# ScalarE takes the softmax normalization of an attention unit from GpSimd, as four copies with a per-partition scale

## The chip, the cores and the metric

The kernel runs on one core of a Trainium2 chip. The metric is the device time in microseconds of one execution. Engines are TensorE (PE in the profile, PEld for its weight loads), VectorE (DVE), ScalarE (ACT), GpSimd (POOL) and SyncE (SP), each with its own in-order instruction queue; they are ordered among each other by semaphores only.

## The reference

```python
x = L0_attn_x                                     # (4, 256, 256)
mod = (silu(c) @ wmod).reshape(4, 6, 1, 256)      # sa, ca, ga, sb, cb, gb
h = layernorm(x) * (1 + ca) + sa
x = x + ga * attn(h, Wq, Wk, Wv, Wo)
h = layernorm(x) * (1 + cb) + sb
x = x + gb * moe(h, ...)                          # 16 experts, top 4, and a shared expert

def attn(x, Wq, Wk, Wv, Wo):                      # 16 heads of 128, 4 kv heads, seq 256
    q, k, v = rope(x @ Wq), rope(x @ Wk), x @ Wv
    scores = einsum('bhqd,bhkd->bhqk', q, repeat(k, 4)) * 128 ** -0.5 + causal
    probs = softmax(scores, axis=-1)
    return einsum('bhqk,bhkd->bhqd', probs, repeat(v, 4)) @ Wo
```

All data is float32. The part that the change touches is the division by the row sum in the softmax.

## The kernel before, in words

The attention part goes over 4 batches (b) of 8 units (p), a unit being two heads. A head's 256 query rows are two blocks of 128 partitions. By the causal mask the first block has 128 columns of scores and the second has 256, so a unit's exponentials fill 2 x (128 + 256) = 768 columns of the tile `probs` (`prob[:, r]`, two buffers, r = p % 2). For unit u = 8 b + p the steps are:

- TensorE: `scores` (L535, L537) into PSUM banks; `prob_transposes` (L548), six 128x128 transposes of the normalized probabilities; `times_v` (L562, L564); `project_out` (L579); and ahead of use `project_k` (L493), `project_q` (L483), `project_v` (L522).
- VectorE: `maxima` (L1235, L1237), `pT_rest` (L1252: the low part of the transposed probabilities, as every matmul of weight runs in three passes over a high and a low part), `reciprocals` (L1245, L1246), `q_times_cos` (L1220), `k_times_cos` (L1227). In between stand `split_lo` (L1196) and `split_lo_part` (L1211) of weights that arrive, the gates' clamping (L1267 and on) and the router's small operations of the batch before (L1324 and on).
- ScalarE: `exps` (L963, L965) with the row sums by the accumulator, `pT_split` (L974, L975), `rotate_k` (L952, L953), `rotate_q` (L944, L945), `split_hi` (L909, L927), `split_hi_part` (L934), `o_split` (L982).
- GpSimd: `norm_probs` (L1686), one product of the 768 columns with the reciprocals, `k_rope` (L1674, L1679), `q_rope` (L1664, L1669), and for batches 2 and 3 the scatters of router rows (L1707).

All orders are written out by hand. In step p of a batch TensorE does scores(p + 1), prob_transposes(p), project_q(p + 3), project_out(p - 1), times_v(p); for p of 5 and 7 project_out comes ahead of project_q. ScalarE does pT_split(p), exps(p + 1), rotate_k for every second unit and rotate_q(p + 3), then parts of splits, then o_split(p). VectorE does maxima(p + 1), pT_rest(p), reciprocals(p + 1), q_times_cos(p + 3), then its other work. GpSimd does norm_probs(p + 1), k_rope, q_rope(p + 3).

The semaphores of the change are `exp_ok` (exps done), `rsum_ok` (reciprocals done, `norm_probs` waits for it) and `norm_ok` (normalized, `prob_transposes` waits for it, and so does the reciprocal that is to overwrite `rsum` two units later). `rsum` holds three numbers per head and row, since GpSimd's product goes over six column blocks of 128, and the second row block's reciprocal is written twice, for its two column blocks.

In this document a unit's p is the number of its transposes: the probabilities of the unit with number p are made in step p - 1.

After the attention, the shared expert runs from about 276 to 337 us, and then 47 tiles of routed experts.

Of the kernel before, what the change touches and what calls it, by code (L numbers as in the profile page):

```python
# [5 lines left out]
F32 = mybir.dt.float32  # L6
F32R = mybir.dt.float32r
BF16 = mybir.dt.bfloat16
ACT = mybir.ActivationFunctionType
ALU = mybir.AluOpType  # L10
AX_X = mybir.AxisListType.X

P = 128
# [4 lines left out]
UNITS = HEADS // 2  # L18
# [36 lines left out]
def build(nc, x_d, wq_d, wk_d, wv_d, wo_d, gate_d, up_d, down_d, c_d, wmod_d,  # L55
          cos_d, sin_d, ident_d, causal_d, select_d, out_d):
    with ExitStack() as ctx:
        def sb(name, shape, dt):
            return ctx.enter_context(nc.sbuf_tensor(name, shape, dt))
# [21 lines left out]
        neg_half = sb("neg_half", [P, BATCH + 1, NT], F32)  # L81
        nmax = sb("nmax", [P, 2, 2, 2], F32)
        sums = sb("sums", [P, 2, 2, 2], F32)
        rsum = sb("rsum", [P, 2, 2, 3], F32)
        rmax = sb("rmax", [P, NT], F32)
        rexp = sb("rexp", [P, NT, EXPERTS], F32)
        rtot = sb("rtot", [P, 2, NT], F32)
# [100 lines left out]
        prob = probs[:, :].rearrange("p (r n) -> p r n", r=2)  # L188
# [710 lines left out]
        def _(act):  # L899
# [38 lines left out]
            def rotate_q(b, p):  # L938

                u, r = UNITS * b + p, p % 2  # L940
                act.wait_ge(q_ok, u + 1)
                if not (b == 0 and p < 2):
                    act.wait_ge(q_add, u - 1)
                nc.scalar.activation(rot[0:64, r], q_ps[64:128, :, :], ACT.Copy)  # L944
                nc.scalar.activation(rot[64:128, r], q_ps[0:64, :, :], ACT.Copy).then_inc(q_rot, 1)  # L945
# [9 lines left out]
            def exps(b, p):  # L955
# [10 lines left out]
                                             accum_out=sums[:, r, j, 1:2])  # L966
                e.then_inc(exp_ok, 1)

            def pT_split(b, p):
                u = UNITS * b + p  # L970
                act.wait_ge(pT_ok, u + 1)
                if not (b == 0 and p == 0):
                    act.wait_ge(o_ok, u)
                nc.scalar.activation(pT[:, 0, 0:2 * SEQ], bank[4][:, :], ACT.Copy).then_inc(pT_hi, 1)  # L974
                nc.scalar.activation(pT[:, 0, 2 * SEQ:], bank[5][:, 0:2 * P], ACT.Copy).then_inc(pT_hi, 1)  # L975
# [44 lines left out]
            rotate_q(0, 1)  # L1020
            split_hi(3)
            exps(0, 0)
            rotate_q(0, 2)

            def batch(b, first, last):
                for p in range(UNITS):
                    if p == 0:
                        v_split(b, 0)
                    if not first and p == 3:
                        h_split(norm2(b - 1), b - 1)  # L1030
                    if last and p == UNITS - 1:
                        nc.scalar.preload_act_table(ACT.Silu)
                        silu_of(0)
                    pT_split(b, p)
                    if not first and p == 5:
                        router_exps(b - 1)
                    if first and p in (2, 6):
                        rows_copy({2: 0, 6: 2}[p])
                    if not last and p == 4:
                        h_split(norm1(b + 1), b + 1)  # L1040
                    if p < UNITS - 1:
                        exps(b, p + 1)
                    elif not last:
                        exps(b + 1, 0)
                    if not first and p == 6:
                        row_evict(b - 1, misc)
                    if p == 0:
                        v_split(b, 1)
                    ahead = p + LOOKAHEAD
                    if ahead < UNITS or not last:  # L1050
                        ab, ap = (b, ahead) if ahead < UNITS else (b + 1, ahead - UNITS)
                        if ap % 2 == 0:
                            rotate_k(ab, ap // 2)
                        rotate_q(ab, ap)
                    if last and p == UNITS - 1:
                        break
                    if first and p == 0:
                        split_hi(4)
                    if first and p == 1:
                        split_hi(5)  # L1060
                    if last and p in (4, 5):
                        split_hi(SHARED_AT + 2 * p - 8)
                        split_hi(SHARED_AT + 2 * p - 7)
                    for i, k in parts_in_unit(b, p, UNITS):
                        split_hi_part(i, k)
                    o_split(b, p)
                    if first and p in (4, 6):
                        rows_copy({4: 1, 6: 3}[p])
# [44 lines left out]
            b, p = BATCH - 1, UNITS - 1  # L1113
# [33 lines left out]
        def _(dve):  # L1147
# [92 lines left out]
            def reciprocals(b, p):  # L1240
                u, r = UNITS * b + p, p % 2
                dve.wait_ge(exp_ok, u + 1)
                if not (b == 0 and p < 2):
                    dve.wait_ge(norm_ok, u - 1)
                nc.vector.reciprocal(rsum[:, r, :, 0:1], sums[:, r, :, 0:1])  # L1245
                nc.vector.reciprocal(rsum[:, r, :, 1:3], sums[:, r, :, 1:2].to_broadcast([P, 2, 2])).then_inc(rsum_ok, 1)  # L1246

            def pT_rest(b, p):
                u = UNITS * b + p
# [324 lines left out]
            b = BATCH - 1  # L1574
# [69 lines left out]
        def _(pool):  # L1644
# [33 lines left out]
                    pool.wait_ge(s_ok, 2 * n - 2)  # L1678
                nc.gpsimd.tensor_tensor(kT[:, n % 2, :], krot, kcos, ALU.add).then_inc(k_add, 1)  # L1679

            def norm_probs(b, p):
                u, r = UNITS * b + p, p % 2
                pool.wait_ge(rsum_ok, u + 1)
                e = prob[:, r, :].rearrange("p (k n) -> p k n", k=6)
                by = rsum[:, r].rearrange("p h k -> p (h k)").unsqueeze(2).to_broadcast([P, 6, P])
                nc.gpsimd.tensor_tensor(e, e, by, ALU.mult).then_inc(norm_ok, 1)  # L1686

            def add_x(b):
                pool.wait_ge(y_read, b + 1)
                nc.gpsimd.tensor_tensor(xs[:, b], xs[:, b], ybuf[:, :, :], ALU.add).then_inc(x1_ok, 1)  # L1690
# [45 lines left out]
            q_rope(0, 0)  # L1736
            k_rope(0, 1)
            q_rope(0, 1)
            norm_probs(0, 0)
            q_rope(0, 2)  # L1740

            def batch(b, first, last):
                for p in range(UNITS):
                    if not first and p == 1:
                        add_x(b - 1)
                    if first and p in (1, 3, 5, 6):
                        gate_diagonals({1: 0, 3: 1, 5: 2, 6: 3}[p])
                    if p < UNITS - 1:
                        norm_probs(b, p + 1)
                    elif not last:  # L1750
                        norm_probs(b + 1, 0)
                    ahead = p + LOOKAHEAD
                    if ahead < UNITS or not last:
                        ab, ap = (b, ahead) if ahead < UNITS else (b + 1, ahead - UNITS)
                        if ap % 2 == 0:
                            k_rope(ab, ap // 2)
                        if not first and p == 1:
                            power(stats2(b - 1), OF_NORM2)
                        q_rope(ab, ap)
                    if first and p == 2:  # L1760
                        power(1, slice(1, BATCH))
                    if b >= 2 and p >= 1:
                        scatter(b - 2, (p - 1) // TOP_K, (p - 1) % TOP_K)
                    if b >= 2 and p == UNITS - 1:
                        scatter(b - 2, p // TOP_K, p % TOP_K)
                    if last and p >= 4:
                        split_lo(SHARED_AT + p - 4)
# [91 lines left out]
```

## Time and profile before

| | |
|---|---|
| median of 3 runs | 472.06 us (470.22 to 475.82) |
| profiled execution | 472.1 us, its span 470.3 us |
| mean granted TensorE clock | 0.968 of full speed |
| TensorE busy | 411.4 us, 87% of the span |
| VectorE busy | 306.8 us, 65% |
| GpSimd busy | 304.1 us, 65% |
| ScalarE busy | 269.3 us, 57% |

The span runs from the first to the last instruction of the profiled execution. An engine is busy while an instruction of it is in work; waiting on a semaphore isn't counted. The shares are averages over the whole kernel, whose attention part takes the first 280 us or so.

### The profile page before, as it was taken

The page shows a single profiled execution, that of the slowest core. Times are in us where ns is not written, and L with a number is a line of the kernel's source. Part 1 is how long each engine was busy: PE and PEld are TensorE (multiplying, and loading weights), DVE is VectorE, ACT ScalarE, POOL GpSimd, SP SyncE. Part 2 cuts the span into 40 slices and gives each one's busy share as a digit, 9 for nine tenths or more (in the row PEclk, how much of TensorE's full clock was granted, in tenths as well). Part 3 has the DMA queues.
Part 4 walks back from the last instruction along what each step waited for, and adds up shares of the span by engine and source line. Part 5 has one row for each costly group of instructions (what it writes and reads, how often), then busy time and mean ns, then how long its engine had stood idle before and what let it go on. Part 6 is the DMA issues. An engine that isn't in the chain of part 4 may idle for free.

```text
span 470.3 us, 9075 instructions
## 1 busy us (share of the span) xinstructions
PE 411.4 (87%) x2545; PEld 362.9 (77%) x2545; DVE 306.8 (65%) x1041; ACT 269.3 (57%) x759; POOL 304.1 (65%) x247
## 2 busy tenths in 40 slices
PE   3798799999989887999999999999998999999600
PEld 3586688889977775887878888888887899999500
DVE  3557685557766888757678563587897666666326
ACT  2546657677766646675756872553587565656300
POOL 1475677658746646878668985367467777777713
PEclk9989989999999999999999999999999999999955
DMA  7591089999930001000000223355778788887684
GB/s 240 209 339 39 0 260 346 340 338 341 338 100 23 1 22 24 24 26 14 37 1 24 80 82 101 99 162 157 219 212 165 119 134 126 135 127 109 68 233 136
DMA packets 55449, 65.31 MB, mean 139 GB/s; under 512 B 3561, under 2 KB 48745, under 8 KB 55401
## 3 DMA queue, kind: packets, MB, share of 16 engines
q1 hardware_dynamic: 47096, 54.04, 37.7%
q0 software_dynamic: 8304, 10.69, 14.0%
q8 instruction: 23, 0.38, 0.3%
q14 instruction: 26, 0.20, 0.2%
HBM read 29.09 MB, written 35.62 MB: 138 GB/s over the span
## 4 chain that ended last, share of the span: by engine, by line
PE 51%; DVE 19%; ACT 12%; issue 8%; DMA 5%; POOL 3%; SPq 1%; ACTq 0%; DVEq 0%; POOLq 0%
PE bank L676 9%; PE bank L700 7%; PE bank L642 7%; PE bank L579 5%; PE bank L653 4%; PE bank L483 4%; ACT probs L965 3%; ACT work L945 3%; PE bank L522 2%; DMA sums<-out_of,ids 2%; PE bank L688 2%; ACT work L944 2%; PE bank L662 2%; DVE work L1220 2%; ACT probs L963 2%
## 5 line engine op out<-in xcount | busy, mean ns | idle before, releaser
L1721 POOL DMA_INDIRECT sums<-out_of,ids x47 | 77.8, 1655 | 27.9 <-ACT out_of L1107 20.4
L1686 POOL TENSOR_TENSOR probs<-probs,rsum 128x768 f32<-128x768 f32 x32 | 47.1, 1471 | 66.4 <-DVE rsum L1246 66.3
L579 PE MATMUL bank<-wo,oT 128*128 128x256 f32 x256 | 60.8, 380 | 0.0
L676 PE MATMUL bank<-w_all,xT 128*128 x282 | 56.8, 337 | 1.8 <-ACT w_all L927 0.7
L579 PEld LDWEIGHTS bank<-wo,oT 128*128 128x128 f32 x256 | 46.6, 190 | 5.5
L483 PE MATMUL bank<-hT,wq 128*128 128x256 f32 x360 | 49.9, 288 | 0.3 <-DVE work L1220 0.2
L676 PEld LDWEIGHTS bank<-w_all,xT 128*128 128x128 f32 x282 | 44.2, 188 | 4.2 <-issue 3.8
L483 PEld LDWEIGHTS bank<-hT,wq 128*128 128x128 f32 x360 | 45.1, 190 | 2.1 <-DVE work L1220 0.8
L1669 POOL TENSOR_TENSOR qT<-work 128x512 f32<-128x512 f32 x32 | 44.3, 1384 | 2.5
L700 PE MATMUL bank<-w_all,aT 88*128 x282 | 45.1, 296 | 0.0
L1664 POOL TENSOR_TENSOR work<-work,sinT 128x512 f32<-128x512 f32 x32 | 43.5, 1358 | 1.5 <-ACT work L945 1.5
L963 ACT ACTIVATE probs<-bank,nmax 128x128 f32<-128x128 f32 x64 | 23.6, 369 | 34.9 <-DVE nmax L1237 34.6
L1707 POOL DMA_INDIRECT x_rows<-row,slot_of x32 | 32.4, 1012 | 13.2 <-issue 7.1
L1220 DVE TENSOR_TENSOR work<-bank,cosT 128x512 f32<-128x512 f32 x32 | 22.1, 691 | 27.6 <-ACT work L945 27.6
L562 PE MATMUL bank<-pT,v 128*128 128x512 f32 x96 | 31.1, 432 | 9.4 <-DVE pT L1252 8.0
L700 PEld LDWEIGHTS bank<-w_all,aT 88*128 88x128 f32 x282 | 36.4, 190 | 0.5 <-issue 0.5
L642 PE MATMUL bank<-hT,sgu 128*128 128x512 f32 x132 | 34.9, 407 | 0.0
L537 PE MATMUL bank<-kT,qT 128*128 128x256 f32 x128 | 34.1, 390 | 0.0
L1252 DVE TENSOR_TENSOR pT<-bank,pT 128x512 fp32r<-128x512 f32 x64 | 32.4, 547 | 0.3 <-ACT pT L974 0.2
L974 ACT ACTIVATE pT<-bank 128x512 fp32r<-128x512 f32 x32 | 19.1, 598 | 22.1 <-PE bank L548 21.8
L965 ACT ACTIVATE probs<-bank,nmax 128x256 f32<-128x256 f32 x64 | 30.6, 478 | 0.0
L548 PEld LDWEIGHTS bank<-ident,probs 128*128 128x128 f32 x192 | 22.9, 145 | 9.2 <-POOL probs L1686 6.7
(199 smaller groups left out, 978.1 us busy)
## 6 DMA issues: line engine op xcount, KB each, us to landing
x_rows<-blank SPq DMA_DIRECT2D x4, 4968.0 KB, 36.2
x_of_tile<-x_rows SPq DMA_DIRECT2D x47, 138.0 KB, 2.5
raw<-gate_up_dram SPq DMA_DIRECT2D x10, 512.0 KB
sums<-blank SPq DMA_DIRECT2D x3, 1152.0 KB, 8.1
summed<-sums SPq DMA_DIRECT2D x12, 256.0 KB, 5.3
raw<-down_dram SPq DMA_DIRECT2D x8, 352.0 KB
raw<-wq_dram SPq DMA_DIRECT2D x4, 512.0 KB
wo<-wo_dram SPq DMA_DIRECT2D x4, 512.0 KB, 8.4
```

Of the source, the lines that this page charges most:

```text
L483: mm = nc.tensor.matmul(q_ps[:, j, :], wq[:, ws, c, (2 * p + j) * HD:(2 * p + j + 1) * HD], hT[:, xsel, c, b * SEQ:(b + 1) * SEQ], start=( ...
L537: mm = nc.tensor.matmul(s1_ps[:, j, :], qT[:, r, j, P:SEQ], kT[:, g % 2, :], start=True, stop=True, skip_group_check=True)
L579: mm = nc.tensor.matmul(y_ps[:, t, :], oT[:, j, t * P:(t + 1) * P], wo[:, 2 * p + j, :], start=(p == 0 and j == 0 and t == 0), stop=(p == ...
L642: mm = nc.tensor.matmul(ps[:, :], sgu[:, n, ws, kc, i, :], hT[:, xsel, kc, half * HALF:(half + 1) * HALF], start=(k == 0), stop=(k == 3 * ...
L676: mm = nc.tensor.matmul(gu_ps[t % 2], xT[:, t % 2, xsel, kc, :], w_gu[:, e, ws, kc, :, :].rearrange("p e g n -> p (e g) n"), start=(k == 0 ...
L700: mm = nc.tensor.matmul(yt_ps[t % 2], aT[0:HALF_INNER, t % 2, as_, k, :], w_dn[0:HALF_INNER, e, ws, k, :].rearrange("p e n -> p (e n)"), s ...
L963: nc.scalar.activation(prob[:, r, at:at + P], s0_ps[:, j, :], ACT.Exp, bias=nmax[:, r, 0, j:j + 1], scale=-1.0, accum_out=sums[:, r, j, 0:1])
L965: e = nc.scalar.activation(prob[:, r, at + P:at + 3 * P], s1_ps[:, j, :], ACT.Exp, bias=nmax[:, r, 1, j:j + 1], scale=-1.0, accum_out=sums ...
L1664: nc.gpsimd.tensor_tensor(rot[:, r], rot[:, r], sinT[:, :].unsqueeze(1).to_broadcast([P, 2, SEQ]), ALU.mult).then_inc(q_sin, 1)
L1669: nc.gpsimd.tensor_tensor(qT[:, r], rot[:, r], qcos[:, r], ALU.add).then_inc(q_add, 1)
L1686: nc.gpsimd.tensor_tensor(e, e, by, ALU.mult).then_inc(norm_ok, 1)
L1721: nc.gpsimd.indirect_dma_start(sums_d[t % SUMS][:, :], bass.IndirectOffsetOnAxis(ids[:, t % IDS:t % IDS + 1], 0), out_of[:, t % 4, :], Non ...
```

## The change

`norm_probs` moves from GpSimd to ScalarE. There it is four activations of type Copy, one for each head and row block, each reading and writing 128 or 256 columns in place with the row's reciprocal as a per-partition scale. In ScalarE's order it stands behind rotate_q of the same step and ahead of the splits and o_split. The two reciprocals of a unit become one, and `rsum` loses the doubled column. GpSimd's queue has its ropes, scatters and other work as before, without the product.

```diff
-        rsum = sb("rsum", [P, 2, 2, 3], F32)
+        rsum = sb("rsum", [P, 2, 2, 2], F32)
...
+            def norm_probs(b, p):
+                u, r = UNITS * b + p, p % 2
+                act.wait_ge(rsum_ok, u + 1)
+                for j in range(2):
+                    for n, cols in enumerate((slice(3 * j * P, (3 * j + 1) * P), slice((3 * j + 1) * P, 3 * (j + 1) * P))):
+                        i = nc.scalar.activation(prob[:, r, cols], prob[:, r, cols], ACT.Copy, scale=rsum[:, r, j, n:n + 1])
+                i.then_inc(norm_ok, 1)
...
             exps(0, 0)
+            norm_probs(0, 0)
             rotate_q(0, 2)
...
                         rotate_q(ab, ap)
                     if last and p == UNITS - 1:
                         break
+                    if p < UNITS - 1:
+                        norm_probs(b, p + 1)
+                    else:
+                        norm_probs(b + 1, 0)
                     if first and p == 0:
                         split_hi(4)
...
-                nc.vector.reciprocal(rsum[:, r, :, 0:1], sums[:, r, :, 0:1])
-                nc.vector.reciprocal(rsum[:, r, :, 1:3], sums[:, r, :, 1:2].to_broadcast([P, 2, 2])).then_inc(rsum_ok, 1)
+                nc.vector.reciprocal(rsum[:, r, :, :], sums[:, r, :, :]).then_inc(rsum_ok, 1)
...
-            def norm_probs(b, p):
-                u, r = UNITS * b + p, p % 2
-                pool.wait_ge(rsum_ok, u + 1)
-                e = prob[:, r, :].rearrange("p (k n) -> p k n", k=6)
-                by = rsum[:, r].rearrange("p h k -> p (h k)").unsqueeze(2).to_broadcast([P, 6, P])
-                nc.gpsimd.tensor_tensor(e, e, by, ALU.mult).then_inc(norm_ok, 1)
...
-            norm_probs(0, 0)
...
-                    if p < UNITS - 1:
-                        norm_probs(b, p + 1)
-                    elif not last:
-                        norm_probs(b + 1, 0)
```

## Rows read from the trace of the kernel before

**Rows 1.** Windows: length; busy PE, PEld, DVE, ACT, POOL; clock; DMA share; GB/s.

```profile
86.00:150.00 64.00, 61.26 (x391) 54.72 (x390) 41.56 (x138) 44.48 (x134) 41.30 (x35) 1.00 0.83 252
...
213.00:276.00 63.00, 59.62 (x371) 51.39 (x370) 46.08 (x161) 42.24 (x126) 49.85 (x43) 1.00 0.11 38
276.00:337.00 61.00, 61.00 (x294) 50.52 (x293) 38.34 (x121) 27.33 (x57) 32.51 (x29) 1.00 0.45 133
```

**Rows 2.** The chain that ended last, by engine.

```profile
PE 51%; DVE 19%; ACT 12%; issue 8%; DMA 5%; POOL 3%; SPq 1%; ACTq 0%; DVEq 0%; POOLq 0%
```

**Rows 3.** Waits of TensorE from 26 to 282 us: total, times, longest.

```profile
PE bank L562 <- DVE pT L1252: 8.0, 7, 2.4
PE bank L548 <- POOL probs L1686: 1.5, 6, 0.4
PE bank L493 <- DVE place L1368: 1.5, 2, 1.0
PE bank L562 <- DVE v L1257: 1.4, 1, 1.4
```

**Rows 4.** Timeline of a unit, batch 2, p = 2: start, duration, instruction.

```profile
179.65 0.16 DVE L1246 RECIPROCAL rsum<-sums 128x4 f32<-128x4 f32 x1
...
179.88 1.47 POOL L1686 TENSOR_TENSOR probs<-probs,rsum 128x768 f32<-128x768 f32 x1 [4.38 <-DVE rsum L1246]
...
180.31 1.03 PE L537 MATMUL bank<-kT,qT 128*128 128x256 f32 x4
...
180.96 0.59 ACT L945 ACTIVATE work<-bank 64x512 f32<-64x512 f32 x1
...
181.41 0.88 PE L548 MATMUL bank<-ident,probs 128*128 128x128 f32 x6
```

**Rows 5.** Groups of instructions: busy us, mean ns, idle time before them.

```profile
L965 ACT ACTIVATE probs<-bank,nmax 128x256 f32<-128x256 f32 x64 | 30.6, 478 | 0.0
L963 ACT ACTIVATE probs<-bank,nmax 128x128 f32<-128x128 f32 x64 | 23.6, 369 | 34.9 <-DVE nmax L1237 34.6
...
L927 ACT ACTIVATE w_all<-raw 128x256 fp32r<-128x256 f32 x4 | 1.4, 406 | 0.0
...
L927 ACT ACTIVATE w_all<-raw 128x128 fp32r<-128x128 f32 x3 | 0.9, 299 | 0.0
...
L1686 POOL TENSOR_TENSOR probs<-probs,rsum 128x768 f32<-128x768 f32 x32 | 47.1, 1471 | 66.4 <-DVE rsum L1246 66.3
```

**Rows 6.** Timeline, batch 2: rotate_q's end and the transposes, p = 4 and 7.

```profile
196.86 0.59 ACT L945 ACTIVATE work<-bank 64x512 f32<-64x512 f32 x1
...
197.62 0.82 PE L548 MATMUL bank<-ident,probs 128*128 128x128 f32 x6
...
218.62 0.59 ACT L945 ACTIVATE work<-bank 64x512 f32<-64x512 f32 x1
...
219.38 0.88 PE L548 MATMUL bank<-ident,probs 128*128 128x128 f32 x6
```

**Rows 7.** Timeline of VectorE and GpSimd, 40 to 43 us.

```profile
40.30 1.23 DVE L1196 TENSOR_TENSOR wq<-raw,wq 128x1024 fp32r<-128x1024 f32 x1 [0.39 <-ACT wq L909]
40.34 2.33 POOL L1664 TENSOR_TENSOR work<-work,sinT 128x512 f32<-128x512 f32 x1
...
41.79 0.92 DVE L1267 TENSOR_SCALAR gate_sign<-gate_cols 128x16 f32<-128x16 f32 x1
42.74 0.17 DVE L1269 TENSOR_SCALAR gate_sign<-gate_sign 128x16 f32<-128x16 f32 x1
```

**Rows 8.** Timeline of VectorE and GpSimd, 144 to 148 us.

```profile
144.31 1.61 DVE L1324 TENSOR_SCALAR probs<-rexp,rtot 128x16 f32<-128x16 f32 x2
...
145.96 1.30 POOL L1669 TENSOR_TENSOR qT<-work 128x512 f32<-128x512 f32 x1
146.31 1.31 DVE L1211 TENSOR_TENSOR w_all<-raw,w_all 128x320 fp32r<-128x320 f32 x1
```

**Rows 9.** Busy time and granted clock (third number from the end), 58 to 59 us.

```profile
58.00:59.00 1.00, 1.00 (x6) 0.91 (x5) 0.37 (x1) 0.97 (x2) 1.00 (x1) 0.50 0.00 0
```

## The prediction

> **What bounds the kernel now.** I read the stretches first, then the chain, the waits of TensorE, and single units of the timeline. Each batch of eight attention units keeps TensorE busy for 60 of some 64 us, while GpSimd, whose work the change lightens, is busy 41 to 50 us of it and ScalarE, which gets the work, 42 to 44 [rows 1]. The chain that ended last lies on TensorE for half the span; GpSimd holds 3% of it [rows 2]. So GpSimd is no bound by its load. What counts is when one unit's probabilities are ready, against the moment at which TensorE wants to transpose them. The waits of TensorE in the attention part are few: 1.5 us before the transposes for GpSimd's product, against 8.0 us before times_v for VectorE's pT_rest and 1.5, 1.4, 1.4, 1.0 and 0.8 us for other results of VectorE (14 us in all, in six groups of this view, of which the three largest are shown) [rows 3]. What there is to win on the handover itself is that 1.5 us at most.
>
> A unit, told by the one of batch 2 with p = 2, whose reciprocals end at 179.81: GpSimd multiplies from 179.88 to 181.35, and the transposes start at 181.41, just when the scores of the next unit end, at 181.34 [rows 4]. GpSimd's product and TensorE's own work arrive together, with no slack. Meanwhile ScalarE does rotate_k and rotate_q, until 181.55 [rows 4]. GpSimd stood idle 66.3 us in all until reciprocals came [rows 5]: it normally starts the product at once.
>
> **Part 1: four copies on ScalarE.** No row of before shows a Copy with a per-partition scale, so its cost is bounded. The nearest Copies without one, SBUF to SBUF, take 299 ns for 128x128 and 406 for 128x256 [rows 5], and instructions of ScalarE follow each other some 0.1 us before the one ahead has ended (seen wherever two of them stand back to back in the timeline). Four give 2 x (0.299 + 0.406) - 3 x 0.1 = 1.1 us. The other bound is the Exp of the same two shapes, which has a per-partition bias and an accumulator: 369 and 478 ns, 1.69 for four with no overlap [rows 5]. With the overlap it is 1.4. I take 1.5: the Exp is nearest in shape and in having a pointer operand, and these copies read SBUF and not PSUM. So 32 x 1.5 = 48 us go to ScalarE; 42 to 44 busy us a batch become 54 to 56 of 64. That is no bound by load, but no longer loose. The Trainium skill (ScalarE: Activation LUTs, What ACT_TABLE_LOAD costs) says that each per-partition pointer operand adds about 93 ns to an ACTIVATE, and gives 186 ns + 0.833 ns a column without one; an estimate by it is 1.48 us for the four, and 1.1 if the pointer were free. The traces here can't part the pointer from the accumulator.
>
> **Part 2: where they stand.** ScalarE gets to norm_probs only after rotate_k and rotate_q. In the unit of rows 4 the probabilities are ready at 181.55 + 1.5 + 0.05 (a semaphore, as between 181.35 and 181.41) = 183.1, and TensorE, which began at 181.41, is 1.7 us late. The same sum, the end of rotate_q + 1.55 less the start of the transposes, gives by the unit's number p in its batch: for p = 2 this 1.7 (three batches; in batch 1 nothing); for p = 4, 197.45 + 1.55 - 197.62 = 1.4 [rows 6] (all four, 1.0 to 1.7); for p = 7, 219.21 + 1.55 - 219.38 = 1.4 [rows 6] (two); for p = 5 and 6, where project_q stands later in TensorE's order, 0.9 and 0.6 (three each). For p = 0, 1 and 3 it is zero or less: there TensorE has a projection of k or v in between, or GpSimd was itself late. Sum 5.1 + 5.5 + 2.8 + 2.7 + 1.8 = 17.9 us of lateness, in 15 units.
>
> Behind norm_probs on ScalarE are queued split_hi(4), split_hi(5), the expert parts, o_split and pT_split. o_split has room: its reader project_out stands behind the transposes, which wait anyway, and pT_split needs the transposes. The two split_hi have none: VectorE waited for ScalarE's copy ahead of split_lo, until 40.30 [rows 7] and again 10 us later, with maxima behind it on VectorE and TensorE behind maxima. Each comes 1.5 later: 3.0 us. The expert parts are read by VectorE three units later and cost nothing. SyncE's loads wait for both splits of the piece four before; the change issues and moves no DMA.
>
> TensorE's later waits for VectorE absorb part of this, because VectorE's chain doesn't run through norm_probs. I went unit by unit, carrying the delay of TensorE and that of exps. Batch 0: 4.9 late + 3.0, less the 1.7 that the longest wait for pT (2.4 [rows 3]) swallows, less 0.3 of slack: 5.9. Batch 1: 3.9 late, less waits of 0.6, 1.0, 1.0 and 0.9 behind them: 0.4. Batch 2: 6.0 less 3.2: 2.8. Batch 3: 3.1 less 1.8: 1.3. Sum +10.4 us, so 10.5 are absorbed. From 276 to 337 us TensorE is busy 61.0 of 61 [rows 1], and all of that only shifts.
>
> **Part 3: GpSimd loses 47.1 us** [rows 5]. No load of GpSimd is waited for, but small VectorE operations stand while GpSimd works: a 128x16 operation took 0.92 us from 41.79, and the next one like it 0.17, beside a GpSimd rope of 2.33 us that ended at 42.67 [rows 7]. Such bursts lie ahead of maxima on VectorE and hold it: two 128x16 operations took 1.61 us from 144.31, then split_lo 1.31 until 147.62, when GpSimd had ended its rope at 147.26; maxima goes after that [rows 8]. Without the product a rope starts when rotate_k or rotate_q has ended: in that unit about 142.2 in place of 143.1, so 0.9 us earlier. Units without rotate_k give 0 to 0.65, or 1.2 where the reciprocals came late. Twelve units have such a burst, and by 0.8 each VectorE would be some 10 us earlier, which takes the sum of part 2 to about +0.5. The bounds of this relief are then 0 and 10. I take 6: GpSimd's remaining operations of 1.3 us still meet VectorE's, and TensorE collects only what it waits for. The Trainium skill (SBUF — State Buffer, Who interferes with whom) says that GpSimd and a VectorE instruction with two SBUF inputs or in a two-port mode exclude each other for the whole instruction. The 0.92 beside 0.17 us agrees.
>
> **Part 4: one reciprocal for two.** It saves 0.1 us at most (the second lasts 0.16 and overlaps the first [rows 4]) while ScalarE is in rotate_q, whose end comes later than the reciprocals': nothing.
>
> **Sum.** 472.1 (the profiled execution: 470.3 of span and 1.8 around it, equal to the median of 472.06) + 17.9 + 3.0 - 10.5 - 6.0 = 476.5, that is +0.9%.
>
> **The rivals.** (1) Slower: no relief. GpSimd's ropes only shift, VectorE's bursts meet them as before, and each late transpose counts: 472.1 + 10.4 = 482.5. For it: ScalarE's queue becomes stiff, 56 of 64 us. Against: the bursts end just after GpSimd does. It holds if VectorE's small operations keep their lengths. (2) Faster: VectorE's bursts come free of GpSimd altogether. TensorE's 14 us of waits for VectorE go; of the lateness only p = 4 to 6, where mostly no burst is ahead, stays, 5.5 + 2.7 + 1.8 = 10, less 3 for the exps that come earlier: 472.1 - 14 + 7 = 465. Against it: two ropes of 1.3 us a unit remain. (3) The copies cost 1.1: 0.4 less for each of 15 late units and each of the two splits, 6.8, of which some 4 aren't already absorbed: 472.5, no change.
>
> **How the numbers follow.** A measurement of this kernel can tell about 1% from no change. The forecast gets 0.50: 473 to 480, two thirds of it within 1% (up to 476.8). Rival 1 gets 0.25, slower; rival 2 0.13, faster; rival 3 0.12, within 1%. That makes faster 0.13, within 1% 0.45, slower 0.42. The range takes in rival 1 up to 483 and half the way to rival 2, 468; the forecast's own is 473 to 480.
>
> **What would show it.** In the profile after: four ACTIVATEs a unit of about 390 and 500 ns on the new line; TensorE waiting before its transposes for ScalarE's probs, some 15 times and 10 to 18 us, in place of 1.5; its 8.0 us before times_v down to some 4; VectorE's 128x16 operations shorter; GpSimd idle before the ropes until ScalarE's work ends. The prediction is wrong if the copies leave the bounds of 1.1 and 1.7 us, if TensorE doesn't wait at the transposes for p = 2 and 4, or if TensorE's clock changes. It was granted 0.50 from 58 to 59 us and up to 61 [rows 9], after the wait of 2.4 us; one more such fall of some 3.4 us costs up to 1.7, one less gives back as much at most.

## The result, and the profile after

The kernel after takes 475.09 us in the median of 20 runs (470.13 to 479.23), the kernel before 471.14 us in 20 runs (467.67 to 475.82). The ratio is 1.0074, with a 95% interval of 1.0042 to 1.0106: 3.5 us slower, where the prediction had 0.9% and 4.4 us. (The ratio, here and below, leaves out executions in a slower state, which are more than 1.5% above the fastest of the same kernel, so it isn't quite the ratio of the two medians.) The profiled execution of the change has a span of 472.8 us against 470.3.

The page after: busy shares, the chain, and two groups.

```profile
PE 409.8 (87%) x2545; PEld 362.8 (77%) x2545; DVE 298.0 (63%) x1009; ACT 311.9 (66%) x887; POOL 254.5 (54%) x215
...
PE 48%; ACT 19%; DVE 15%; issue 8%; DMA 6%; POOL 2%; SPq 1%; ACTq 0%; DVEq 0%; POOLq 0%
...
L1676 POOL TENSOR_TENSOR work<-work,sinT 128x512 f32<-128x512 f32 x32 | 40.9, 1279 | 61.4 <-ACT work L945 61.4
```

GpSimd lost 50 of 304 us, ScalarE gained 43 of 269. The chain [rows 2] has moved from 12% to 19% on ScalarE, and VectorE's part fell from 19 to 15%. GpSimd's idle time of 66 us, which stood before the product [rows 5], now stands before the ropes and ends when rotate_q (L945) does. VectorE is busy 8.8 us less (298.0 against 306.8). The merged reciprocals are at most 4.7 of that (10.3 us in 64 before, 5.6 in 32 after); a run below, which puts GpSimd's load back and changes nothing else, puts 5.9 us of it on GpSimd.

The waits of TensorE after, from 26 to 282 us (total, times, longest), which answer to [rows 3]:

```profile
PE bank L548 <- ACT probs L974: 17.7, 16, 1.8
PE bank L562 <- DVE v L1269: 1.4, 1, 1.4
PE bank L493 <- DVE wq L1209: 1.3, 1, 1.3
PE bank L562 <- DVE pT L1264: 1.2, 3, 0.8
```

The wait before the transposes went from 1.5 to 17.7 us, the one before times_v from 8.0 to 1.2. These two rows alone would make 9.4 us, not 3.5. Over all waits of this stretch TensorE stands 23.5 us in place of 17.4, since several small ones went too. So most of the change is that TensorE waits in another place, and the rows don't close the sum to the microsecond. All of the net loss lies in the attention: the last transposes start at 283.17 in place of 280.30, the first matmul of the routed experts (L676) at 340.3 in place of 337.4.

The same unit as in [rows 4], after:

```profile
179.60 0.18 DVE L1258 RECIPROCAL rsum<-sums 128x4 f32<-128x4 f32 x1 [0.91 <-ACT probs L965]
...
180.34 1.03 PE L537 MATMUL bank<-kT,qT 128*128 128x256 f32 x4
...
180.99 0.59 ACT L945 ACTIVATE work<-bank 64x512 f32<-64x512 f32 x1
...
181.60 1.49 ACT L974 ACTIVATE probs<-probs,rsum 128x128 f32<-128x128 f32 x4
...
183.15 0.87 PE L548 MATMUL bank<-ident,probs 128*128 128x128 f32 x6 [1.78 <-ACT probs L974]
```

The reciprocal is done at 179.78, and ScalarE, in rotate_q until 181.58, makes it wait 1.8 us. The four copies take 1.49 together, the transposes start at 183.15. The prediction had 183.1 and 1.7 us of waiting.

VectorE after, at the place of [rows 7]:

```profile
38.33 1.29 POOL L1676 TENSOR_TENSOR work<-work,sinT 128x512 f32<-128x512 f32 x1 [6.14 <-ACT work L945]
39.69 1.27 POOL L1681 TENSOR_TENSOR qT<-work 128x512 f32<-128x512 f32 x1
40.75 1.30 DVE L1209 TENSOR_TENSOR wq<-raw,wq 128x1024 fp32r<-128x1024 f32 x1 [1.78 <-ACT wq L909]
...
42.31 0.17 DVE L1279 TENSOR_SCALAR gate_sign<-gate_cols 128x16 f32<-128x16 f32 x1
```

Both steps of the prediction stand in these four rows. VectorE waits 1.78 us for ScalarE's split_hi, where it waited 0.39 [rows 7]: the copies stand ahead of it on ScalarE. But GpSimd's ropes have ended at 40.96, and the small operation on 128x16 takes 0.17 us, not 0.92. The maxima that follow start at 43.06 in place of 44.24. This one operation is no clean proof of the relief: the kernel without any normalization (below) still has it at 0.91, beside a rope, and three operations on 128x2 of VectorE became longer in the kernel after (0.84 us in the mean, 0.17 before). Which small operation meets a rope changes with the timing; the sum over VectorE is what counts.

The groups after, which answer to [rows 5]: the copies took 396 and 495 ns, and hardly ever waited for a reciprocal.

```profile
L974 ACT ACTIVATE probs<-probs,rsum 128x256 f32<-128x256 f32 x64 | 31.7, 495 | 0.0
...
L974 ACT ACTIVATE probs<-probs,rsum 128x128 f32<-128x128 f32 x64 | 25.3, 396 | 1.2 <-DVE rsum L1258 0.5
```

### The profile page after: what moved, and what is told of

Read it like the earlier page. It is cut to its first block, busy times and chain, and to the rows that moved or that the text cites. A ratio compares the mean times of both kernels' runs of the same rounds, so it can differ in the third digit from the quotient of the medians.

```text
span 472.8 us, 9139 instructions
## 1 busy us (share of the span) xinstructions
PE 409.8 (87%) x2545; PEld 362.8 (77%) x2545; DVE 298.0 (63%) x1009; ACT 311.9 (66%) x887; POOL 254.5 (54%) x215
## 4 chain that ended last, share of the span: by engine, by line
PE 48%; ACT 19%; DVE 15%; issue 8%; DMA 6%; POOL 2%; SPq 1%; ACTq 0%; DVEq 0%; POOLq 0%
PE bank L676 7%; PE bank L642 6%; PE bank L700 6%; PE bank L579 5%; PE bank L653 4%; ACT probs L974 4%; ACT probs L965 3%; DMA sums<-out_of,ids 3%; PE bank L483 3%; ACT work L944 3%; PE bank L548 3%; ACT probs L963 2%; ACT work L945 2%; PE bank L522 2%; PE bank L688 2%
## 5 line engine op out<-in xcount | busy, mean ns | idle before, releaser
L1726 POOL DMA_INDIRECT sums<-out_of,ids x47 | 76.3, 1624 | 29.0 <-ACT out_of L1120 17.5
L1676 POOL TENSOR_TENSOR work<-work,sinT 128x512 f32<-128x512 f32 x32 | 40.9, 1279 | 61.4 <-ACT work L945 61.4
L579 PE MATMUL bank<-wo,oT 128*128 128x256 f32 x256 | 62.4, 387 | 0.5 <-ACT oT L990 0.5
L676 PE MATMUL bank<-w_all,xT 128*128 x282 | 56.7, 336 | 1.7 <-issue 0.6
L974 ACT ACTIVATE probs<-probs,rsum 128x128 f32<-128x128 f32 (+1 forms) x128 | 47.8, 445 | 1.2 <-DVE rsum L1258 0.5
L676 PEld LDWEIGHTS bank<-w_all,xT 128*128 128x128 f32 x282 | 44.1, 188 | 4.1 <-issue 4.0
L548 PE MATMUL bank<-ident,probs 128*128 128x128 f32 x192 | 27.5, 280 | 17.8 <-ACT probs L974 17.7
L548 PEld LDWEIGHTS bank<-ident,probs 128*128 128x128 f32 x192 | 21.8, 142 | 26.9 <-ACT probs L974 25.2
L1686 POOL TENSOR_TENSOR kwork<-kwork,sinT 128x256 f32<-128x256 f32 x16 | 12.7, 793 | 54.3 <-ACT kwork L953 54.3
L537 PE MATMUL bank<-kT,qT 128*128 128x256 f32 x128 | 33.1, 381 | 0.0
```

The lines of the kernel that those rows point to most:

```text
L537: mm = nc.tensor.matmul(s1_ps[:, j, :], qT[:, r, j, P:SEQ], kT[:, g % 2, :], start=True, stop=True, skip_group_check=True)
L548: tr = nc.tensor.transpose(dst, prob[:, r, at:at + P], ident[:, :])
L579: mm = nc.tensor.matmul(y_ps[:, t, :], oT[:, j, t * P:(t + 1) * P], wo[:, 2 * p + j, :], start=(p == 0 and j == 0 and t == 0), stop=(p == ...
L676: mm = nc.tensor.matmul(gu_ps[t % 2], xT[:, t % 2, xsel, kc, :], w_gu[:, e, ws, kc, :, :].rearrange("p e g n -> p (e g) n"), start=(k == 0 ...
L974: i = nc.scalar.activation(prob[:, r, cols], prob[:, r, cols], ACT.Copy, scale=rsum[:, r, j, n:n + 1])
L1676: nc.gpsimd.tensor_tensor(rot[:, r], rot[:, r], sinT[:, :].unsqueeze(1).to_broadcast([P, 2, SEQ]), ALU.mult).then_inc(q_sin, 1)
```

## The experiments

Twelve kernels were timed in three groups, each beside the kernel before, which had medians of 469.8 to 470.4 us in them.

### GpSimd's load alone: nobody normalizes, and GpSimd does a spare product

`e1_no_norm` takes the product away and gives it to nobody. It leaves out the division by the sums, so its output isn't the reference's:

```diff
-                pe.wait_ge(norm_ok, u + 1)
+                pe.wait_ge(rsum_ok, u + 1)
...
-            norm_probs on ScalarE, and its calls
```

> The kernel after without norm_probs: nobody multiplies by the reciprocals, and the transposes wait for the reciprocals alone. Left out: the division of the probabilities by their sums. It shows what taking the product off GpSimd gives by itself. My theory (relief of some 6 us on VectorE's bursts, and 1.5 us of handover): TensorE doesn't wait before its transposes, its waits before times_v fall to some 4 us, ratio to before 0.984 (464 us). If GpSimd's load matters to nobody (rival 1): only the handover goes, 0.997. If VectorE's bursts come free of GpSimd altogether (rival 2): 14 us or more, 0.968 or less.

Measured: 464.79 us, ratio 0.9885 (0.9839 to 0.9931): 5.4 us faster than before. TensorE's largest waits in it:

```profile
PE bank L562 <- DVE pT L1250: 4.0, 4, 1.8
PE bank L612 <- issue: 1.6, 2, 0.8
PE bank L493 <- DVE place L1366: 1.4, 2, 0.9
```

No wait before the transposes, and 4.0 in place of 8.0 us before times_v, as expected. The gain is 2 us less than the 7.5 that I gave, relief and handover together, though the interval (3.2 to 7.6 us) just holds the 7.5. Rival 1, no relief, would have given 0.997 and falls; so does rival 2, at 0.968.

`e2_spare_product` is the kernel after with a product of the same size put back on GpSimd:

```diff
+            def spare_product(b, p):
+                u = UNITS * b + p
+                pool.wait_ge(rsum_ok, u + 1)
+                if u:
+                    pool.wait_ge(spare_ok, u)
+                e = ident[:, :].unsqueeze(1).to_broadcast([P, 6, P])
+                nc.gpsimd.tensor_tensor(spare[:, :].rearrange("p (k n) -> p k n", k=6), e, e, ALU.mult).then_inc(spare_ok, 1)
```

> The kernel after, and GpSimd does a product of the same 128x768 elements at norm_probs' old place in its order, behind the same wait for the reciprocals, from a constant tile into a tile that nobody reads. It puts GpSimd's load back and leaves the handover on ScalarE. My theory (the change's +3.5 us are 9.5 of lateness less 6 of relief): ratio to before 1.020 (481 us), VectorE's small operations long again. Rival 1 (no relief): the same as the kernel after, 1.007. Rival 2 (relief 10 or more): 1.03.

Measured: 479.19 us, ratio 1.0217 (1.0164 to 1.0271), where 1.020 was expected. Its product costs GpSimd what norm_probs did, and the waits of TensorE are:

```profile
L1701 POOL TENSOR_TENSOR spare<-ident 128x768 f32<-128x768 f32 x32 | 46.9, 1467 | 72.8 <-DVE rsum L1260 72.7
```

```profile
PE bank L550 <- ACT probs L976: 18.2, 16, 1.8
PE bank L564 <- DVE pT L1266: 4.4, 5, 1.8
PE bank L495 <- DVE wq L1211: 2.2, 1, 2.2
```

The busy shares:

```profile
PE 408.3 (86%) x2545; PEld 361.1 (76%) x2545; DVE 303.9 (64%) x1009; ACT 312.1 (65%) x887; POOL 301.0 (63%) x247
```

The lateness is the same as in the kernel after (18.2 against 17.7). The wait before times_v is at 4.4 us, between the 8.0 before and the 1.2 after: about half of that fall comes with the late transposes, the other half with the relief. VectorE, which does the same work in this kernel and in the kernel after, is busy 303.9 against 298.0 us, and the router's operations on 128x16 take 811 ns in the mean, 510 in the kernel after and 879 before. TensorE waits for a rope of GpSimd only once, for 0.8 us, in both kernels and before. So the relief reaches TensorE by VectorE and not by ropes that are ready earlier. The difference to the kernel after, 1.0217 against 1.0074 or 6.7 us, is what GpSimd's idle time is worth here. The two intervals don't overlap, but they leave some 3 us to either side.

### ScalarE's load alone, and the length of the copies

`e6_spare_copies` is the kernel before, GpSimd normalizing, with four copies of the same kind on ScalarE at the place of the change (in every unit but the first), from constants into a tile that nobody reads:

```diff
+            def spare_copies(b, p):
+                ...
+                for j in range(2):
+                    at = 3 * j * P
+                    nc.scalar.activation(spare[:, at:at + P], ident[:, :], ACT.Copy, scale=ident[:, 0:1])
+                    i = nc.scalar.activation(spare[:, at + P:at + 3 * P], mask[:, :], ACT.Copy, scale=ident[:, 0:1])
```

> The kernel before, whose GpSimd still normalizes, and ScalarE does four Copies of the same sizes with a per-partition scale from constant tiles into a tile that nobody reads, at the place that norm_probs takes in the change. It is the load of ScalarE without the handover. My theory: the transposes don't wait for ScalarE; only the two early split_hi come 1.5 us later each, ratio 1.006 (475 us). If the change costs time because ScalarE's queue as such is too full: 1.015 or more, as much as the change with its relief undone.

Measured: 478.21 us, ratio 1.0199 (1.0138 to 1.0260). I expected 1.006; it is the other theory's number. The waits of TensorE:

```profile
PE bank L564 <- DVE pT L1269: 8.3, 6, 2.4
PE bank L581 <- ACT oT L995: 2.9, 5, 1.2
PE bank L537 <- ACT probs L967: 2.3, 3, 1.1
...
PE bank L550 <- POOL probs L1703: 1.3, 6, 0.3
```

The transposes start on time (1.3 us of waits, as before), and still the median is as high as that of the change with its relief undone (1.0217). TensorE now waits for oT (project_out behind o_split) and for the exps, which it hardly did before. ScalarE waits only 3.9 us for the transposes ahead of pT_split, against 21.8 before: it comes late to its own work. So a good part of the cost of the 1.5 us doesn't need the transposes to be late: exps, the rotations, the copies, o_split and pT_split stand in one row.

Not all of the 2.0% is that row, though. TensorE's granted clock differs: the six executions of this kernel had a mean of 0.952 to 0.968 each, those of the kernel before beside it 0.962 to 0.970. The two at 0.965 and 0.968 took 475.87 and 475.48 us; the kernel before took 468.9 to 472.0, median 470.3, in its seven at 0.965 to 0.968. That is 5.4 us or 1.1% at a like clock. The other four, at 0.952 to 0.963, took 477.4 to 482.5 us. The change with its relief undone ran at 0.963 to 0.974, no lower than the kernel before, and lost its 10.2 us there. So the load of ScalarE without the handover is about half of that cost at a like clock, and the rest needs late transposes; why the clock was granted lower here stays open. In the profiled execution TensorE ran at half its clock for some 3.4 us twice, from 157 and from 181 us; the one of the kernel before has such falls at 30 and 57 us.

`e4_no_pointer` is the kernel after without `scale=rsum[...]`; it leaves out the division too.

> The kernel after, its four copies without the per-partition scale. Left out: the division of the probabilities by their sums. Theory (the copies' length decides the lateness): they take 0.30 and 0.41 us in place of 0.396 and 0.495, four 1.1 in place of 1.5; 0.4 less in each of 16 late units and before two splits, some absorbed: 4 us, ratio to before 0.999. If the lateness comes from the place in the queue and the waits behind swallow such small differences: 1.005.

Measured: 471.53 us, ratio 1.0035 (0.9993 to 1.0076), between the two theories, 0.999 and 1.005, with an interval that holds the second and ends just short of the first. The copies took 302 and 402 ns, so the per-partition operand costs 0.09 us each:

```profile
L974 ACT ACTIVATE probs<-probs 128x256 f32<-128x256 f32 x64 | 25.7, 402 | 0.0
...
L974 ACT ACTIVATE probs<-probs 128x128 f32<-128x128 f32 x64 | 19.4, 302 | 1.2 <-DVE rsum L1258 0.5
```

The wait before the transposes fell from 17.7 to 12.2 us in 13 units: 5.5 us, for 16 x 0.4 = 6.4. The three units with p = 6, 0.45 late in the kernel after, are now in time; in two others the wait stayed as it was. By the medians of the ratios 1.8 us of it reached the end, but the intervals of the two kernels overlap, so that even this isn't sure. The length of the copies (rival 3) is worth little. By the Trainium skill (ScalarE: Activation LUTs, What ACT_TABLE_LOAD costs) a pointer operand adds about 93 ns; these rows agree, with 94 and 93.

### The place of the copies, and of the two splits

`e3_norm_first` puts norm_probs ahead of rotate_k and rotate_q:

```diff
                     if p == 0:
                         v_split(b, 1)
+                    if p < UNITS - 1:
+                        norm_probs(b, p + 1)
+                    elif not last:
+                        norm_probs(b + 1, 0)
                     ...
                         rotate_q(ab, ap)
-                    (the same call, here)
```

> The kernel after with norm_probs ahead of rotate_k and rotate_q on ScalarE (in the first unit of a batch behind v_split), so that the probabilities are ready some 1.8 us after exps, as GpSimd had them, and rotate_q comes 1.8 us later. If the late transposes are what costs (my prediction): TensorE's 17.7 us before the transposes go, VectorE's bursts behind rotate_q come later and bring back some waits for pT; ratio to before 0.993 (467 us). If it is ScalarE's time in the row of work from exps to pT_split, wherever the copies stand in it, as the spare copies on the kernel before suggest (1.020): 1.005 or more, with new waits of TensorE for exps, oT or q.

Measured: 510.74 us, ratio 1.0886 (1.0843 to 1.0928). The first theory falls. The second, 1.005 or more with new waits for q, has the sign and the place, but nobody expected this size. The first waits of TensorE, then those of VectorE, and one of ScalarE:

```profile
PE bank L562 <- DVE pT L1264: 12.2, 8, 3.1
PE bank L483 <- DVE work L1233: 8.1, 8, 1.9
PE bank L493 <- DVE hbuf L1197: 4.5, 3, 1.8
```

```profile
DVE work L1233 <- ACT work L945: 49.5, 27, 2.9
DVE kwork L1240 <- ACT kwork L953: 30.6, 13, 2.4
```

```profile
ACT probs L974 <- DVE rsum L1258: 11.1, 28, 0.9
```

The wait before the transposes is gone, as expected, but VectorE waits 80 us for the rotations, 38 in the kernel after (28.3 and 9.8). Besides the copies themselves, ScalarE now stands 11.1 us for the reciprocals (0.5 in the kernel after, where rotate_q covers them), with the rotations behind. The rotation is the head of the loop that closes over q_times_cos, VectorE's burst, maxima and exps, and the size of the loss says that there is next to no slack in it. The granted clock is lower too (0.950 to 0.958). Where the diff put the copies, behind the rotations, is the better place on ScalarE, though it doesn't have 1.5 us of slack.

`e5_split_first` puts split_hi(4) and split_hi(5) ahead of norm_probs, in the two steps where they stand.

> The kernel after with split_hi(4) and split_hi(5) ahead of norm_probs in the first two steps. My prediction put 3.0 us on these two waits of VectorE for ScalarE. Theory: 1.5 us come back for each, less a little for transposes that are 1.06 us later still in two units: 2.5 us, ratio to before 1.002. If the relief of GpSimd had already covered them: same as the kernel after, 1.007.

Measured: 473.10 us, ratio 1.0087 (1.0045 to 1.0129): no gain over the kernel after. Waits before the transposes were 18.4 us in 17 units, one more than after, up to 2.2 us. The two splits cost VectorE 1.4 us each in the kernel after (0.39 to 1.78, and the same again ten us later), and with them first nothing comes back in the end; the expected 1.002 lies below the interval. Whether the relief covers them or the copies, now 1.06 us later, take it back, this run doesn't tell.

### Which units lose

`e9_p013_on_act` has ScalarE normalize the units with p = 0, 1 and 3, GpSimd the others, and `e10_rest_on_act` is the complement:

```diff
+ON_ACT = (0, 1, 3)          # e10_rest_on_act: (2, 4, 5, 6, 7)
...
+                if p not in ON_ACT:     # ScalarE's norm_probs
+                    return
...
+                if p in ON_ACT:         # GpSimd's norm_probs
+                    return
```

> The kernel before, but for the units with p = 0, 1 and 3 the four copies are on ScalarE, at the place of the change; the other five units of a batch stay with GpSimd. These are the units for which my prediction found no lateness, with relief ahead of eight of their bursts, and they include one of the two split_hi. Theory (the ledger by units holds): ratio to before 0.991 (466 us), TensorE without a wait for ScalarE's probs. If ScalarE's load costs wherever it stands: three eighths of the change, 1.003, or more without the relief.

> The complement: p = 2, 4, 5, 6 and 7 on ScalarE, p = 0, 1 and 3 with GpSimd as before. All of the lateness, the other split_hi and the smaller part of the relief. Theory: TensorE waits 15 to 18 us before its transposes as in the kernel after, ratio to before 1.016 (478 us); with e9 it adds up to the change's 1.007. If load alone counts: five eighths, 1.005.

Measured: 467.68 us, ratio 0.9974 (0.9943 to 1.0005), and 476.50 us, ratio 1.0148 (1.0110 to 1.0186). TensorE's first waits in the one and in the other:

```profile
PE bank L563 <- DVE pT L1268: 3.8, 5, 1.0
PE bank L494 <- DVE place L1384: 1.5, 2, 1.0
...
PE bank L549 <- ACT probs L977: 1.0, 1, 1.0
```

```profile
PE bank L549 <- ACT probs L977: 18.0, 16, 1.8
PE bank L563 <- DVE pT L1268: 5.1, 5, 1.8
```

The complement has all of the waits that the prediction foresaw, 18.0 us in 16. Of p = 0, 1 and 3 one unit is late after all, p = 3 of batch 0, by 1.0 us; it is late by as much in the kernel after. The loss of the complement came as expected (1.016), and five eighths of the change, 1.005, is out. The gain of the first was expected at 0.9% and is 0.3, at the edge of what the runs can tell from nothing. Its interval holds neither that 0.991 nor the 1.003 of load alone. The wait before times_v fell by 4.2 us, and VectorE is busy 6.0 us less (300.8 against 306.8), so relief was there; that ScalarE's load took the rest of it back is likely by `e6_spare_copies`, but not shown for these units. The two add up to +1.2%, the change has +0.7; the intervals allow that.

### Other engines for the product

`e8_half` gives the first head to ScalarE (two copies) and the second to GpSimd (128x384), `e12_p013_rest_half` does so only where p isn't 0, 1 or 3 and leaves those wholly to ScalarE. The core of both:

```diff
-                for j in range(2):
+                for j in range(1):      # e12_p013_rest_half: 2 if p in (0, 1, 3) else 1
...
+                e = prob[:, r, 3 * P:].rearrange("p (k n) -> p k n", k=3)
+                by = rsum[:, r, 1].unsqueeze(2).to_broadcast([P, 3, P])
+                nc.gpsimd.tensor_tensor(e, e, by, ALU.mult).then_inc(norm2_ok, 1)
```

> The normalization shared: ScalarE does the first head's two copies at the place of the change, GpSimd the second head's 128x384 product at its old place; the reciprocals as before. Lateness 0.8 us less in each unit and ScalarE's added time halved, against half of GpSimd's relief. Theory: lateness and queue cost fall from 9.5 to some 3 us (the first 0.75 us of a delay are the ones most often hidden), relief 3 of 6: ratio to before 1.000. If cost and relief both simply halve: 1.004.

> p = 0, 1 and 3 wholly on ScalarE, the other units shared by heads as in the run that halved all (0.9993): ScalarE the first head, GpSimd the second. Theory: the full relief where there is no lateness, half of both elsewhere: 0.993, between the run with p = 0, 1 and 3 alone and the halved one, or a little below either. If the halved units' lateness of 8 us stays as it was there: 0.997.

Measured: 468.70 us, ratio 0.9993 (0.9965 to 1.0022), and 469.50 us, ratio 0.9989 (0.9958 to 1.0021). The halves cost and give nothing: TensorE's wait before the transposes is 8.3 and 9.0 us, before times_v 4.5 and 3.1. The first came as expected (1.000), and cost and relief that both simply halve, 1.004, lies outside its interval. The second was expected at 0.993, which is out, or at 0.997, which its interval holds along with no change.

`e7_on_vector` does all four as tensor_scalar on VectorE behind the reciprocal, `e11_vector_half` two of them, with GpSimd's half beside:

```diff
                 nc.vector.reciprocal(rsum[:, r, :, :], sums[:, r, :, :]).then_inc(rsum_ok, 1)
+                dve.wait_ge(rsum_ok, u + 1)
+                for j in range(2):      # e11_vector_half: the first head alone
+                    for n, cols in enumerate((...)):
+                        i = nc.vector.tensor_scalar(prob[:, r, cols], prob[:, r, cols], rsum[:, r, j, n:n + 1], None, ALU.mult)
+                i.then_inc(norm_ok, 1)
```

> The kernel after with the normalization on VectorE, four tensor_scalar operations right behind the one reciprocal, where VectorE otherwise waits for rotate_q (28.3 us in 30 times); ScalarE's order is that of before. The kernel without any normalization ran at 0.9885. Estimate: a tensor_scalar of 128x256 took 0.40 us of VectorE in the trace (two in 0.79), four of ours some 1.3 us, 0.3 to 0.5 more than the idle time; probabilities ready as early as GpSimd had them. Theory (GpSimd relieved, ScalarE free): 0.993 (467 us), TensorE with next to no wait at the transposes. If VectorE's queue is as tight as ScalarE's: 1.00 or more.

> VectorE normalizes the first head by two tensor_scalar operations (0.41 and 0.49 us when all four were there) right behind the reciprocals, GpSimd the second head's 128x384 product (0.83 us); ScalarE as before. VectorE waited 26 us for rotate_q in 30 units, 0.8 each, about what the two take. Theory (what the four cost was the delay of q_times_cos beyond that idle time): 0.993. If the two engines' operations exclude each other and stand one behind the other: 1.00.

Measured: 477.13 us, ratio 1.0141 (1.0099 to 1.0184), and 479.24 us, ratio 1.0210 (1.0170 to 1.0251). Both miss 0.993. The other theory of the first, 1.00 or more if VectorE's queue is tight, holds; the second is slower than its other theory too, which had 1.00. (The first ran at a granted clock of 0.960 to 0.962 in five of six executions, the kernel before beside it at 0.963 to 0.975; its one at 0.968 took 475.3 us against 470.2 to 470.6.) The operations of the first and of the second:

```profile
L1249 DVE TENSOR_SCALAR probs<-probs,rsum 128x256 f32<-128x256 f32 x64 | 31.6, 493 | 0.0
L1249 DVE TENSOR_SCALAR probs<-probs,rsum 128x128 f32<-128x128 f32 x64 | 26.3, 411 | 1.1
```

```profile
L1252 DVE TENSOR_SCALAR probs<-probs,rsum 128x256 f32<-128x256 f32 x32 | 32.0, 998 | 0.0
L1252 DVE TENSOR_SCALAR probs<-probs,rsum 128x128 f32<-128x128 f32 x32 | 27.4, 857 | 1.1
L1693 POOL TENSOR_TENSOR probs<-probs,rsum 128x384 f32<-128x384 f32 x32 | 27.0, 843 | 76.5 <-DVE rsum L1249 76.4
```

Four operations of 0.41 and 0.49 in the mean are up to 1.8 us, for 0.8 of idle time, and q_times_cos comes later by the rest. Even these means are not of VectorE alone, as some of the operations meet a rope: the shortest of all took 0.27 us, the longest 1.56. With GpSimd's product beside them the same operations take 0.86 and 1.00 us, twice as long: halving the number saved VectorE nothing. A single unit of the second run shows how:

```profile
103.06 2.26 DVE L1252 TENSOR_SCALAR probs<-probs,rsum 128x128 f32<-128x128 f32 x2
103.10 0.83 POOL L1693 TENSOR_TENSOR probs<-probs,rsum 128x384 f32<-128x384 f32 x1 [4.36 <-DVE rsum L1249]
103.89 1.28 POOL L1671 TENSOR_TENSOR work<-work,sinT 128x512 f32<-128x512 f32 x1
```

The first of the two took 0.96 us beside the product of 0.83, the second 1.39 beside the rope of 1.28. VectorE is done at 105.32, 0.15 us after GpSimd. So each stands for one instruction of GpSimd, whatever its own length: the product holds up the first, and the rope behind it the second.

## Why the prediction was right, and where it wasn't

- **The time.** +0.9% forecast, +0.74% measured (0.42 to 1.06). The chances were 0.45 for within 1%, 0.42 for slower. The closeness of the two numbers is part luck: the relief was a choice of 6 between bounds of 0 and 10, and two terms below were off.
- **The copies (part 1).** 396 and 495 ns and 1.49 us for four, against 1.5. Taking the Exp with its pointer operand as the nearest row was right, the Copy without one (1.1) wasn't.
- **The lateness (part 2).** 15 units and 17.9 us forecast, 16 waits and 17.7 us measured. By p, forecast and then measured: p = 2 three units, 5.1 and 4.5 us; p = 4 four, 5.5 and 5.6; p = 5 three, 2.7 and 3.0; p = 6 three, 1.8 and 1.3; p = 7 two, 2.8 and 2.4. The number of units is as forecast for each p. The sixteenth, 1.0 us at p = 3 of batch 0, was not. The forecast is of lateness against the start before, where 1.5 us of waits for GpSimd were already in.
- **What absorbs it (part 2).** The sum without relief was +10.4 us. With GpSimd's load put back the change costs 1.0217, or 10.2 us (7.7 to 12.7). By batches it was less exact. The last transposes of batches 0 to 3 start at 91.23, 152.52, 219.38 and 280.30 us before, at 93.53, 157.31, 226.22 and 286.71 in the profile of `e2_spare_product`. So it falls behind by 2.5, 2.1 and -0.4 us in batches 1, 2 and 3, where the forecast had 0.4, 2.8 and 1.3. Their sums, 4.1 and 4.5, agree. So the waits of batch 1 absorbed less than I took, and those of batch 3 more. The prediction's "60 of some 64 us" of TensorE for each batch is too high for two of them: the stretches 26 to 86 and 150 to 213 us have 55 of 60 and 56 of 63.
- **The relief (part 3).** I took 6 between 0 and 10. The spare product measures it at 6.7 us on the kernel after (some 3 to either side), and without the product the kernel is 5.4 us faster, handover included. VectorE is busy 5.9 us less for it. Rival 1 falls by the first, rival 2 by both. That small operations of VectorE beside a rope are the way is shown; that twelve bursts by 0.8 us are the right count isn't.
- **The two splits (part 2), 3.0 us: a term mis-sized.** VectorE waits the forecast 1.4 us longer at each, but putting the splits first gives nothing back (1.0087). In batch 0, where both stand, the forecast without relief was 5.9 us; the profile of `e2_spare_product` loses 3.5 there (its first transposes start at 32.26 us, before at 33.48), up to 5.2 if the clock fall near 58 us, which only the profile before has, cost the 1.7 that I gave it. So the excess, if it is one, is a part of the 3.0. With an interval of 7.7 to 12.7 for the whole, no other term need be wrong by as much.
- **"o_split has room", and ScalarE "no bound by load" (part 2 and 1): wrong as a cause.** The spare copies cost 2.0% with the transposes on time, 1.1% at a like clock, where only the two splits, 0.6%, were expected. In the change itself o_split held TensorE for just 0.5 us: it had room there because the transposes were late themselves. The right sum came from the right 1.5 us. That it reaches the end through the handover alone was my story, and the runs show that about half of it would have come through ScalarE's row of work anyway.
- **The reciprocal (part 4).** The copies wait for rotate_q, and for rsum only 0.5 us in two units, as forecast; no run prices the merged reciprocal by itself.
- **TensorE's clock.** The mean granted clock is 0.968 in both; the fall near 58 us is gone in the profile after (1.00 from 50 to 60), one shows later (0.97 over 150 to 213 us). The 18 executions behind the ratio have 0.968 in the mean, the kernel before 0.966 to 0.968 in the three groups. So it decides nothing between these two kernels, unlike for the spare copies.

## What to carry to other kernels

Moving an operation to the engine that is less busy is worth what it unblocks, less what it delays in the row behind it; both are read from single units, by asking what has ended last at each handover, and neither from the busy shares, by which 47 us leave one engine and 43 land on another, and both have room. Put the load alone on each engine (a spare product, spare copies) to price the two sides apart: here 6.7 us of gain on one engine and some 10 of loss on the other. Compare the granted clock before reading such a price: of the 2.0% of the spare copies 1.1 are left at a like clock. The version to keep is the one before: the best of the others, ScalarE for the three units with slack, was 0.3% faster with an interval that holds no change.

## What the runs showed of the hardware

- GpSimd holds VectorE up in SBUF even where neither is anywhere near full. VectorE's tensor_scalar on 128x128 took 411 ns in the mean without GpSimd's product and 857 with the 128x384 product beside it, on 128x256 493 and 998. In the unit shown each lasted 0.1 us longer than the instruction of GpSimd that it stood beside (0.96 for 0.83, 1.39 for 1.28). GpSimd was hardly slowed: its product took 843 ns in the mean there, and 828 in `e8_half`, where VectorE has no such operations. The Trainium skill (SBUF — State Buffer, Who interferes with whom) says of VectorE's two-port modes, which tensor_scalar can enter, that whichever of the two engines issues first gets the shared ports for its whole instruction and the other is blocked. The second of the two operations agrees. For the first the recorded start of VectorE is 0.04 us ahead of GpSimd's, and it was VectorE that stood, so the order of the recorded starts didn't tell here who would wait.
- A Copy on ScalarE with a per-partition scale took 396 ns for 128x128 and 495 for 128x256 from SBUF to SBUF, 302 and 402 without the scale, and four in a row 1.49 us.
